# First stage of a graph layer with 16-bit paired masks, two sort fields and ten raw pairs

**Profiler page.** One profiled execution on the slowest core, in us unless ns is written; L12 is line 12 of the kernel. 1 busy time (PEld: TensorE's weight loads), 2 busy tenths in 40 slices (PEclk: granted clock), 3 DMA queues, 4 the chain that ended last, 5 costly groups with the idle time before them and its releaser, 6 DMA issues. The chain is left out here.

```text
span 716.4 us, 15655 instructions
## 1 busy us (share of the span) xinstructions
PE 625.0 (87%) x4511; PEld 564.4 (79%) x4511; DVE 547.0 (76%) x1843; ACT 485.0 (68%) x1140; POOL 502.0 (70%) x482
## 2 busy tenths in 40 slices
PE   1989786999999999999999999999999999999440
PEld 1767565999999999999999998888888888888310
DVE  5999939767776767656556789999999989898650
ACT  3699924576677676666566667877778787877640
POOL 4999936677777777777777604767677667666573
PEclk9999979999999999999999999999999999999855
DMA  5733225798998998877776698999999999997621
GB/s 166 232 118 100 78 87 164 251 340 284 338 306 304 319 298 311 259 253 237 253 239 230 219 306 279 297 294 321 315 325 304 338 327 307 312 315 246 210 93 43
DMA packets 69953, 179.38 MB, mean 250 GB/s; under 512 B 12830, under 2 KB 28640, under 8 KB 69871
## 3 DMA queue, kind: packets, MB, share of 16 engines
q1 hardware_dynamic: 49727, 130.22, 54.4%
q0 software_dynamic: 19584, 47.23, 20.8%
q10 hardware_dynamic: 560, 0.92, 0.5%
HBM read 101.70 MB, written 82.94 MB: 258 GB/s over the span
## 5 line engine op out<-in xcount | busy, mean ns | idle before, releaser
L790 DVE TENSOR_TENSOR xt_low<-xt_ps,xt_high 128x512 fp32r<-128x512 f32 x231 | 158.6, 687 | 109.9 <-ACT xt_high L1021 108.9
L1197 PE MATMUL y_ps<-w_high,xt_high 128*128 128x256 f32 x712 | 201.8, 283 | 0.0
L1197 PE MATMUL y_ps<-w_high,xt_low 128*128 128x256 f32 x712 | 201.6, 283 | 0.0
L1197 PE MATMUL y_ps<-w_low,xt_high 128*128 128x256 f32 x712 | 201.4, 283 | 0.0
L1021 ACT ACTIVATE xt_high<-xt_ps 128x512 fp32r<-128x512 f32 x231 | 138.5, 601 | 76.3 <-PE xt_ps L1165 75.5
L1059 ACT ACTIVATE y_out<-y_ps,rstd 128x256 f32<-128x256 f32 x356 | 148.7, 472 | 54.1 <-DVE rstd L828 54.1
L597 POOL DMA_INDIRECT out_rows<-y_fix,fix_at x99 | 98.9, 999 | 78.3 <-ACT y_fix L1093 57.9
L1197 PEld LDWEIGHTS y_ps<-w_high,xt_low 128*128 128x128 f32 x712 | 136.1, 191 | 7.8
L568 POOL DMA_INDIRECT gathered<-in_x,src_at x105 | 110.0, 1047 | 46.0 <-issue 28.1
L1165 PE MATMUL xt_ps<-ident,x_in 128*128 128x128 f32 (+1 forms) x784 | 119.4, 276 | 23.3 <-DMA x_in<-in_x 8.0
L1197 PEld LDWEIGHTS y_ps<-w_low,xt_high 128*128 128x128 f32 x712 | 136.6, 192 | 0.9
(11 more groups left out here) (172 smaller groups left out, 995.3 us busy)
## 6 DMA issues: line engine op xcount, KB each, us to landing
out_rows<-y_out SPq DMA_DIRECT2D x97, 512.0 KB, 5.8
x_in<-in_x SPq DMA_DIRECT2D x96, 512.0 KB, 5.7
message_in<-message_rows SPq DMA_DIRECT2D x99, 128.0 KB
column_of<-out_rows SPq DMA_DIRECT2D x9, 512.0 KB, 6.7
out_rows<-column_of SPq DMA_DIRECT2D x9, 512.0 KB, 4.3
ranks<-rank_table SPq DMA_DIRECT2D x12, 256.0 KB, 6.7
w_rel<-in_L_gnn_weight SPq DMA_DIRECT2D x1, 2048.0 KB, 11.5
gathered<-in_x,src_at POOLq DMA_INDIRECT x105
```

What stands on the lines that cost most here:

```text
L790: nc.vector.tensor_tensor(xt_low[:, q % XT_RING, :], xt_ps[q % 2][:, :], xt_high[:, q % XT_RING, :].bitcast(F32), ALU.subtract).then_inc(l ...
L1197: return nc.tensor.matmul(to, xt[:, at_row:at_row + P], w, start=start, stop=stop)
```

**Starting point.**

| | before |
|---|---|
| median of 3 runs, us | 716.91 (716.5 to 718.65) |
| span of the profiled execution, us | 716.4 |
| PE / DVE / ACT / POOL busy in the span | 87% / 76% / 68% / 70% |
| PE busy from 80 to 100 us, granted clock | 12.3 us of 20, 0.74 |
| first and last start of a sort mask on VectorE (line 759), us | 30.2, 100.2 |
| lane masks on GpSimd (line 604) | 56 of 98, at 12.6 to 95.3 us |
| main-loop and message pairs behind the first stage | 178 + 53 |

**Computes.**

```python
hx = einsum('ni,rio->rno', x, weight)            # 8 relations
msg = hx[edge_type, src]                         # one row for each edge
agg = segment_sum(msg, dst, num_segments=50000)
node = agg * sqrt(0.5) + h_bias + (x @ loop_weight) * sqrt(0.5)
out = layernorm(x + node, axis=-1)
```

**Patch.** Masks of the first stage are laid out so that two edge columns lie next to each other in memory (the innermost dimension `c=2`), and all operands of their building are 16-bit. One instruction builds 14 columns instead of 7. The sort carries two fields instead of three: `src` and the edge number are written as 16-bit codes whose bits are read as f16. GpSimd builds no lane masks; VectorE builds them all, and four of the 14 half groups of column masks, which ScalarE built. `HOLD` goes from 18 to 10.

```diff
-GROUP = 7
-HOLD = 18
+GROUP = 14
+HALF = GROUP // 2
+VECTOR_HALVES = (1, 4, 7, 10)
+HOLD = 10
...
-        FIELDS = 3
+        FIELDS = 2
...
-            for k in range(POOL_LANES, GROUPS):
-                for c in range(k * GROUP, (k + 1) * GROUP):
-                    last = nc.gpsimd.tensor_scalar(lane_mask(c), lane_iota[:, :], node_lo[:, c:c + 1], None, ALU.is_equal)
-                last.then_inc(lo_built_pool, 1)
+            nc.gpsimd.memset(y_fix[:, 4 * GROUP * P // (2 * D):, :], 0.0).then_inc(fix_cleared, 1)
+            pool.wait_ge(fix_cleared, 1)
...
             def build_lanes(k):
-                for c in range(k * GROUP, (k + 1) * GROUP):
-                    last = nc.vector.tensor_scalar(lane_mask(c), lane_iota[:, :], node_lo[:, c:c + 1], None, ALU.is_equal)
+                wait(dve, flag_grouped, 2 * k - 2)
+                nc.vector.tensor_tensor(lo_of[:, k % 2, :, :, :], iota_pairs.unsqueeze(1).broadcast_to([P, HALF, P, 2]),
+                                        pair_columns(node_lo, k).unsqueeze(2).broadcast_to([P, HALF, P, 2]), ALU.is_equal).then_inc(lo_built, 1)
+
+            def build_columns(h):
+                wait(dve, flag_grouped, h - 1)
+                for c, slot in half_columns(h):
+                    last = nc.vector.tensor_scalar(column_of[:, slot, :], column_h[:, :], node_hi[:, c:c + 1], 0.0, ALU.add, ALU.is_gt)
+                last.then_inc(vector_columns, 1)
...
             def build_sort(k):
                 wait(dve, group_sorted, k - 1)
-                nc.vector.tensor_tensor(one_tile[:, to, :], lane_iota[:, 0:MTP].unsqueeze(1).broadcast_to([P, GROUP, MTP]),
-                                        tile_h[:, cols].unsqueeze(2).broadcast_to([P, GROUP, MTP]), ALU.is_equal).then_inc(tiles_marked, 1)
-                nc.vector.tensor_tensor(lane_of[:, to, :], lane_iota[:, :].unsqueeze(1).broadcast_to([P, GROUP, P]),
-                                        lane_h[:, cols].unsqueeze(2).broadcast_to([P, GROUP, P]), ALU.is_equal)
+                wait(dve, masks_sorted, k)
+                nc.vector.tensor_tensor(one_tile[:, :, :, :], iota_pairs[:, 0:MTP, :].unsqueeze(1).broadcast_to([P, HALF, MTP, 2]),
+                                        pair_columns(tile_h, k).unsqueeze(2).broadcast_to([P, HALF, MTP, 2]), ALU.is_equal).then_inc(tiles_marked, 1)
+                nc.vector.tensor_tensor(lane_of[:, k % 2, :, :, :], iota_pairs.unsqueeze(1).broadcast_to([P, HALF, P, 2]),
+                                        pair_columns(lane_h, k).unsqueeze(2).broadcast_to([P, HALF, P, 2]), ALU.is_equal)
                 dve.wait_ge(tiles_marked, k + 1)
-                nc.vector.tensor_tensor(tile_of[:, to, :, :], one_tile[:, to, :].unsqueeze(2).broadcast_to([P, GROUP, FIELDS, MTP]),
-                                        fields[:, cols, :].unsqueeze(3).broadcast_to([P, GROUP, FIELDS, MTP]), ALU.mult).then_inc(masks_sorted, 1)
+                for v in range(FIELDS):
+                    last = nc.vector.tensor_tensor(tile_of[:, k % 2, :, v, :, :], one_tile[:, :, :, :],
+                                                   pair_columns(fields[:, v, :], k).unsqueeze(2).broadcast_to([P, HALF, MTP, 2]), ALU.mult)
+                last.then_inc(masks_sorted, 1)
```

More of the change, by code:

```diff
@@ L13 @@
 I32 = mybir.dt.int32
+U16 = mybir.dt.uint16
 AX_X = mybir.AxisListType.X
@@ L35 @@
 STORE_LATE = 6
-POOL_LANES = 6
+CODE_LOW = 1 << 10
+CODE_SPAN = 25 << 10
+CODE_JUMP = (1 << 15) - CODE_SPAN
 def schedule(mains, messages, fixes):
@@ L80, in gnn_layernorm_kernel @@
     GROUPS = EC // GROUP
-    assert GROUPS * GROUP == EC
+    assert GROUPS * GROUP == EC and GROUP % 2 == 0
+    HALVES = 2 * GROUPS
+    assert N <= 2 * CODE_SPAN and E + CODE_LOW < 30 << 10
     BROWS = 4 * P
@@ L201, in gnn_layernorm_kernel, with pairs_of @@
         rows_i = sb("rows_i", [P, 1], I32)
-        FIELDS = 3
-        lane_of = ranks[:, :, :, :].rearrange("p a b d -> p (a b d)")[:, 0:2 * GROUP * P].rearrange("p (c l) -> p c l", l=P)
+        FIELDS = 2
+        def pairs_of(space, first, count):
+            return space[:, first * GROUP * P:(first + count) * GROUP * P].rearrange("p (b g l c) -> p b g l c", b=count, l=P, c=2)
+        mask_space = y_fix[:, :, :].rearrange("p a d -> p (a d)").bitcast(F16)
+        lane_of, lo_of = pairs_of(mask_space, 0, 2), pairs_of(mask_space, 2, 2)
         sort_space = gathered[:, :, :].rearrange("p a d -> p (a d)").bitcast(F16)
-        tile_of = sort_space[:, 0:2 * GROUP * FIELDS * MTP].rearrange("p (c v m) -> p c v m", v=FIELDS, m=MTP)
-        one_tile = sort_space[:, 2 * GROUP * FIELDS * MTP:2 * GROUP * (FIELDS + 1) * MTP].rearrange("p (c m) -> p c m", m=MTP)
-        column_of = sb("column_of", [P, 2 * GROUP, COLS + 2], F16)
+        tile_of = sort_space[:, 0:2 * GROUP * FIELDS * MTP].rearrange("p (b g v m c) -> p b g v m c", b=2, v=FIELDS, m=MTP, c=2)
+        one_tile = ranks[:, :, :, :].rearrange("p a b d -> p (a b d)")[:, 0:GROUP * MTP].rearrange("p (g m c) -> p g m c", m=MTP, c=2)
+        column_of = sb("column_of", [P, 2 * HALF, COLS + 2], F16)
         late = column_of[:, :, :].rearrange("p c j -> p (c j)")[:, 0:4 * BROWS * D // P].bitcast(F32).rearrange("p (b t d) -> p b t d", t=4, d=D)
         xt_full = message_out[:, :, :].rearrange("p (a t) d -> p a (t d)", t=2)
-        lo_of = y_fix[:, :, :].rearrange("p a d -> p (a d)")[:, 0:32 * P].bitcast(F16).rearrange("p (c l) -> p c l", l=P)
-        lo_of_more = message_in[:, :, :].rearrange("p a d -> p (a d)").bitcast(F16).rearrange("p (c l) -> p c l", l=P)
-        lo_of_last = same[:, :, :].rearrange("p a d -> p (a d)").bitcast(F16).rearrange("p (c l) -> p c l", l=P)
         work = sb("work", [P, 6500], F32)
@@ L222, in scratch @@
             return a if dt == F32 else a.bitcast(dt)
[L224 to L227, removed]
+        rel_i, src_i, dst_i, pos_i, hi_i, lo_i, e1_i, node_i, node_hi_i, src_jump = (scratch(EC, I32) for _ in range(10))
+        rel_f, pos_f, e1_f, dead, node_hi = (scratch(EC) for _ in range(5))
+        lane_h, tile_h, node_lo = (scratch(EC // 2).bitcast(F16) for _ in range(3))
+        fields = scratch(FIELDS * EC // 2).bitcast(F16).rearrange("p (v c) -> p v c", v=FIELDS)
         onehot, running, placed = (scratch(R * EC) for _ in range(3))
@@ L233, in gnn_layernorm_kernel @@
         iota_f = scratch(P)
-        lane_iota = scratch(P // 2).bitcast(F16)
+        iota_pairs = scratch(P).bitcast(F16).rearrange("p (l c) -> p l c", c=2)
         column_i = scratch(COLS + 2, I32)
         column_f = scratch(COLS + 2)
+        column_h = scratch((COLS + 2) // 2).bitcast(F16)
         edges_diff = running[:, 0:COLS]
@@ L239, in gnn_layernorm_kernel @@
         rel_n = scratch(MTP)
-        found = running[:, 0:FIELDS * MTP].bitcast(I32)
-        found_high, found_edge, found_low, empty = (running[:, (FIELDS + i) * MTP:(FIELDS + 1 + i) * MTP].bitcast(I32) for i in range(4))
+        found = running[:, 0:FIELDS * MTP // 2].bitcast(F16)
+        src_code, edge_code, src_far, src_near, empty = (running[:, (1 + i) * MTP:(2 + i) * MTP].bitcast(I32) for i in range(5))
+        codes = running[:, MTP:3 * MTP].bitcast(I32)
         key_i, next_i = (onehot[:, i * P:(i + 1) * P].bitcast(I32) for i in range(2))
@@ L267, in gnn_layernorm_kernel @@
         columns_built = sem("columns_built")
+        fix_cleared = sem("fix_cleared")
+        vector_columns = sem("vector_columns")
         flag_grouped = sem("flag_grouped")
@@ L308, in gnn_layernorm_kernel @@
         late_stored = [sem(f"late_stored{i}") for i in range(2)]
-        lo_built_pool = sem("lo_built_pool")
         stored = [sem(f"stored{i}") for i in range(BLOCK_RING)]
@@ L363, in block_rows, with group_columns, half_columns, columns_by @@
             return table[b * BROWS:b * BROWS + 4 * block_parts(b), :].rearrange("(p t) d -> p t d", t=4)
+        def group_columns(k):
+            return [(g, c) for g in range(HALF) for c in range(2)]
+        def half_columns(h):
+            return [(h * HALF + i, (h % 2) * HALF + i) for i in range(HALF)]
         def lane_mask(c):
[L366 to L371, removed]
+            k, at_c = c // GROUP, c % GROUP
+            return lo_of[:, k % 2, at_c // 2, :, at_c % 2]
+        def columns_by(h, of_vector):
+            return sum((i in VECTOR_HALVES) == of_vector for i in range(h + 1))
         def message_tiles(j):
@@ L411, in startup @@
         def startup(step_f, step_s, step_m, late):
[L413 to L418, removed]
+            for h in range(-1, HALVES + 2):
+                if h >= 3 and h % 2:
+                    step_s((h - 3) // 2)
+                if 0 <= h < HALVES:
+                    step_f(h)
+                for m in raw_pairs(h - late):
                     step_m(m)
@@ L495, in _ @@
                 if s == HOLD + 2:
-                    sp.wait_ge(flag_grouped, GROUPS)
+                    sp.wait_ge(flag_grouped, HALVES)
                     sp.wait_ge(group_sorted, GROUPS)
@@ L599, in scatter_fix @@
```

(72 more changed lines are left out.)

**Forecast.** The prediction took VectorE's masks and GpSimd's lane masks to pace the first stage's end. Lists 31 us earlier, less 20 us for moved pairs, plus 1 us for fewer blocks, gave 12 us less: 705 us, within 694 to 716.

**After the run.** Change in run time: -1.7%.

The changed kernel takes 706.0 us (median of 4 runs, 705.11 to 706.45) against 717.78 us (716.5 to 719.82): a ratio of 0.9832, 95% interval 0.9816 to 0.9848, so 10.9 to 13.2 us less. The profiled execution took 706.45 us and its span is 704.7 us.

The account below looks back on a forecast made before the run.

Parts of the forecast that it names:

- earlier lists: End of the first stage: lists ready near 78 us instead of 109.3 us, 31 us earlier.
- The rate of the new masks: VectorE, first stage: paired masks run near 0.51 ns per element plus 0.17 us fixed, instead of 1.12 ns; 35 us in all.
- The end of the stage: First stage: VectorE done 45 us after starting at about 30 us, lists near 78 us; ScalarE, 44 us of masks, not later.
- The moved pairs: Main loop: eight pairs move in at 2.1 to 2.86 us each, costing 17 to 23 us.
- The second pass of four blocks: Memory: four blocks fewer loaded, normed and stored again, some 4 MB, saving 1 us as TensorE mostly sets the pace.
- The way to a slower kernel: First stage: paired operands still cost 1.12 ns per element, lists at about 106 us, kernel 733 us; slower by over 0.3%: 0.12.
- GpSimd as the pace of the old stage: Old first stage: GpSimd's lane masks, with VectorE's masks, pace its end; TensorE waited 7.7 us for GpSimd's last full group.

**Why the prediction held, and where its terms were off.**

The forecast was 705 us (694 to 716); 706.0 us was measured. Its sum was 31 us for earlier lists (the index lists that end the first stage), less 20 us for the eight raw pairs that no longer fill TensorE's time in that stage and move into the main loop, plus 1 us for four blocks that need no second pass through memory. The traces give 28.2, 17.0 and about 0, and a span 11.7 us shorter, where 12 was forecast. The lists were 2.8 us short of the forecast and the pairs 3 us cheaper than forecast; these two misses cancelled, so that the total came within 1 us is luck, while the main terms and their signs were right.

**Main cause.** The paired 16-bit layout makes VectorE's masks nearly twice as fast, and those masks were the main pace of the first stage. A mask of 1484 elements took 0.93 us; with the same kernel but the pairing undone it took 1.70 us, the lists came at 96.3 instead of 81.1 us, and the kernel took 723.0 us, 0.5% more than the kernel before the change instead of 1.7% less. With ten raw pairs in each, the lists came at 103.4 us with the old masks, at 96.3 us with the rebuilt masks unpaired, and at 81.1 us with the pairing: of 22.3 us the pairing has 15.2 us, and the rest of the rebuilding (GpSimd freed, larger instructions, two sort fields, column masks shared) 7.1 us. With the old masks and the old 18 raw pairs as start, the four combinations of masks and raw pairs are (span of the profiled execution, and in brackets when the lists were ready, us):

| | 18 raw pairs | 10 raw pairs |
|---|---|---|
| old masks | 716.4 (109.3) | 726.3 (103.4) |
| new masks | 698.2 (91.0) | 704.7 (81.1) |

The rebuilt masks are worth 18.2 us at 18 pairs and 21.6 us at ten. The cut to ten raw pairs costs 6.5 us with the new masks and 9.9 us with the old ones. So in these single executions the change is a gain of 18 us with 6.5 us given back. Executions of one kernel differ by up to 5.5 us, and the timed medians make both sizes smaller: the new masks with 18 raw pairs had a ratio of 0.9784 (0.9758 to 0.981) to the kernel before, the change 0.9832 (0.9816 to 0.9848), so about 15.5 us gained and 3.5 us given back.

**The rate of the new masks** was taken from contiguous rows with one f32 source: 0.17 us and 0.51 ns for each element, so 0.93 us for 1484 elements and 1.08 us for 1792. That f16 masks with two sources would run at that rate was assumed without a reason; measured were 0.93 and 1.09 us. The Trainium skill states the rule in "VectorE: DVE Perf Modes", section "What auto-detection actually checks": two results a cycle when every tensor is 16-bit with a step of 1 or -1. This case agrees, 0.93 against 1.70 us for 1484 16-bit elements where only the innermost step of the operands and their order differ; two neighbours in a row were enough of a run.

**The end of the stage** was put at 78 us, from VectorE's masks, with the remark that ScalarE does not end later. That is the step that missed. VectorE ended at 71.5 us, earlier than the 75 us forecast: it began at 26.1 us instead of 30 us and had some 38 us of work instead of 45 (a column mask took 0.25 us from start to start where 0.37 was taken), which outweighed 7.7 us of waits for TensorE's sort matmuls that the sum had at nothing. But ScalarE's last column mask ended at 76.0 us, TensorE, which had waited 7.3 us in all for such masks and was at its lower clock from 74 to 76.5 us, ran the last flag and sort matmuls behind it, and the lists came at 81.1 us. ScalarE's 70 masks were costed as a sum, 44 us; the sum was too high (a mask started every 0.53 us, so 37 us), but ScalarE also copies the raw pairs in between and waited 21.8 us in the stage for TensorE, nearly all of it for what there was to copy, so its masks ended last all the same. With seven of them moved to VectorE the lists came at 77.9 us.

**The moved pairs** were bounded by 2.1 us each (the pace in the message stage) and 2.86 us (in the fix stage, fixes included), and 20 us was taken. They cost 17.0 us, 2.1 us each, in all traces alike: from the first fix to the last main pair it was 250.7 to 251.0 us in three kernels with 18 raw pairs and 267.5 to 268.0 us in four with ten. The fixes are the same 99 in either case, which fits a price without fixes: the upper bound counted work that does not grow with the pairs.

**The second pass of four blocks** was given 1 us; the stretch from lists to last message took 289.6 us before and 289.5 us after. Some 4 MB less saved nothing that can be seen; the matmul part of TensorE was busy in 277 of 289 us of that stretch.

**The way to a slower kernel** was the paired operands running at the old 1.12 ns for each element: lists at 106 us, 733 us. With the pairing undone the elements did cost 1.13 to 1.14 ns, yet the lists came at 96.3 us and the kernel took 723.0 us. The bound added VectorE's work end to end; of the 29 us that undoing the pairing added, 14 us fell into time in which VectorE had waited for TensorE.

**GpSimd as the pace of the old stage,** beside VectorE, was half right. In the old kernel with all lane masks on VectorE the lists came 5.2 us earlier and the kernel took 714.8 us, ratio 0.9945 (0.9924 to 0.9967). GpSimd cost something, but VectorE's masks stood right behind it: without GpSimd TensorE waited 13 times for VectorE's sort masks.

**What to carry to other kernels.**

A broadcast operand need not cost VectorE its faster 16-bit rate: put two independent columns side by side as the innermost dimension, so that every operand has step 1 there. When an early stage becomes shorter, cut or keep the filler work in it by comparing what a unit of it costs on both sides: here a raw pair cost 1.2 us in the stage (9.9 us for eight) and 2.1 us in the main loop. Cost each engine's chain with its waits, not only its sum; here, once VectorE's masks were nearly twice as fast, ScalarE's ended the stage.

**What the runs showed of the hardware.**

- A GpSimd comparison of 128x128 f16 took 0.60 us alone and 2.39 us on average from 29 to 90 us, when VectorE built mostly masks from two SBUF operands (2.86 us from 52 us on, when it built no others): four times as long and more; VectorE's own 2226-element mask took 2.47 us without GpSimd's masks and 2.50 us with them. The Trainium skill, "SBUF — State Buffer", section "Who interferes with whom", names the cause: VectorE's second input comes through the read interface that GpSimd also reads by. The numbers agree in direction, and nearly all of the loss fell on GpSimd.
- A column mask of 394 f16 elements started every 0.25 us on VectorE, from f16 (1.72 us for seven), and every 0.53 us on ScalarE, from f32 (3.70 us for seven).
